# A slot table summed on TensorE, gathers indexed directly, and a weight quantiser moved to the first part of a fused kernel

### What does this kernel compute?

```python
# mixture of experts: E, K, F, C = 64, 8, 192, 128
logits = x @ router_w.T
topk_w, topk_ids = top_k(softmax(logits), K)
topk_w = topk_w / sum(topk_w)
pos = cumsum(onehot(flat_e), axis=0)[arange(N), flat_e] - 1
valid = pos < C
idx = where(valid, flat_e * C + pos, E * C)
x_buf = zeros((E * C + 1, D)).at[idx].set(x[tok])
h = silu(x_buf @ w_gate) * (x_buf @ w_up)
y = h @ w_down
routed = segment_sum(y[idx] * flat_w * valid, tok)
out = routed + silu(x @ sg) * (x @ su) @ ws_down

# bit linear: w_gate, w_up (1024 x 256), w_down (256 x 1024)
scale = 1.0 / clip(mean(abs(w)), 1e-05)
wq = clip(round(w * scale), -1.0, 1.0) / scale
```

### Which lines change?

Routing: instead of a scatter, each chunk builds for each of its two blocks and eight choices a matrix that says which token falls on which slot place (`at_slot`, on VectorE) and a matrix of 64 token numbers and 64 weights that says in which expert (`chosen`, on GpSimd). TensorE multiplies and sums them (16 float32 matmuls of 128 columns a chunk, "tab"), and VectorE adds the result to `slots` in SBUF. The table in device memory, its scatters and its reading back are gone. Experts: the gathers and adds take their indices straight from `idx_all`, and GpSimd's loop is unrolled. The bit layer's weights are loaded one matrix at a time and quantised in the first part's first chunk; two later weight loads and the first experts' weight loads are issued earlier. Eight matmuls with no use for their result stand ahead of the recurrence's loop.

```diff
+        def quantise(n):                      # VectorE, in the first part, once for each of the 3 matrices
+            yield 0.0
+            dve.wait_ge(w_loaded["bit"], n * 16 + 16)
+            V.tensor_reduce(wsum[:, col], wtmp[:], AX.X, ALU.add, apply_absolute_value=True).then_inc(*done("sum"))
+            yield 4.6
+            dve.wait_ge(*PE("sum"))
+            V.tensor_scalar(wsum[:, col], SPX[:, 0:1], 1.0 / (D * INNER), 1e-5, ALU.mult, ALU.max).then_inc(*done("mean"))
...
+            yield 6.0
+            V.tensor_scalar(wtmp[:], wtmp[:], wsc[:, col], ROUND, ALU.mult, ALU.add).then_inc(*done("r"))
+            yield 8.5
+            V.tensor_scalar(wtmp[:], wtmp[:], ROUND, 1.0, ALU.subtract, ALU.min).then_inc(*done("s"))
+            yield 11.0
+            V.tensor_scalar(wq_b[NB_W[n]], wtmp[:], -1.0, None, ALU.max).then_inc(*done("q"))
...
+    Q8_AT = [(24.0, 1.0), (44.0, 1.0), (64.0, 1.0)]
...
+        for _ in range(8):                    # TensorE, ahead of the recurrence's loop
+            keep_busy(bank[4])
         pe.wait_ge(act_s.sem, act_s.all("rec_in"))
...
+                pe.wait_ge(*POOL("aw1"))      # TensorE, end of a routing chunk
+                pe.wait_ge(*DVE("B1"))
+                for b in range(BC):
+                    for k in range(TOPK):
+                        last = nc.tensor.matmul(bk[3][:, 0:2 * NE], at_slot[lane][:, b, k, :], chosen[lane][:, b, k, :],
+                                                start=b == 0 and k == 0, stop=b == BC - 1 and k == TOPK - 1)
+                last.then_inc(*done("tab"))
...
-                for b in range(BC):           # GpSimd, a routing chunk
-                    for k in range(TOPK):
-                        pool.indirect_dma_start(table[:, :], bass.IndirectOffsetOnAxis(ap=slot[lane][:, b, k:k + 1], axis=0),
-                                                rows_w[lane][:, b, k, :], None).then_inc(scattered, 16)
+                for b in range(BC):
+                    pool.wait_ge(*DVE(f"eq{b}"))
+                    nc.gpsimd.tensor_tensor(chosen[lane][:, b, :, 0:NE], same[lane][b][:], over(lg1[lane][:, b, :], TOPK), ALU.mult)
+                    nc.gpsimd.tensor_tensor(chosen[lane][:, b, :, NE:2 * NE], same[lane][b][:], over(gates1[lane][:, b, :], TOPK), ALU.mult)
...
                 for b in range(BC):           # VectorE, a routing chunk
-                    nc.vector.tensor_tensor(same[lane][:], over(key[lane][:, b, :], TOPK), wide(mk[lane][:, b, :], NE), ALU.is_equal)
-                    nc.vector.tensor_tensor(same[lane][:], same[lane][:], over(gates1[lane][:, b, :], TOPK), ALU.mult)
-                    nc.vector.tensor_reduce(weight[lane][:, b, :], same[lane][:], AX.X, ALU.add)
-                dve.wait_ge(slots_free, c + 1)
+                    nc.vector.tensor_tensor(same[lane][b][:], over(key[lane][:, b, :], TOPK), wide(mk[lane][:, b, :], NE), ALU.is_equal)
+                    nc.vector.tensor_tensor(at_slot[lane][:, b], over(C("turned"), TOPK), wide(place_f[lane][:, b, :], P), ALU.is_equal)
...
+                dve.wait_ge(*PE("tab"))
+                nc.vector.tensor_tensor(slots[:].rearrange("p c e -> p (c e)"), bk[3][:, 0:2 * NE], slots[:].rearrange("p c e -> p (c e)"),
+                                        ALU.add).then_inc(*done("tab"))
...
         def gather(pair, par):                # GpSimd, experts
-            for u in range(2):
-                nc.gpsimd.tensor_copy(gidx[:, 2 * par + u:2 * par + u + 1], idx_all[:, bass.ds(2 * pair + u, 1)]).then_inc(gidx_set, 1)
-            pool.wait_ge(gidx_set, 2 * pair + 2)
             for u in range(2):
                 pool.indirect_dma_start(xg[par][:, u, :], None, xn_rows[:, :],
-                                        bass.IndirectOffsetOnAxis(ap=gidx[:, 2 * par + u:2 * par + u + 1], axis=0))
+                                        bass.IndirectOffsetOnAxis(ap=idx_all[:, 2 * pair + u:2 * pair + u + 1], axis=0))
...
-        with pool.Fori(0, NE // RING) as o:
-            for q in QS:
+        for pair in range(NE // 2):
...
             for u in range(2):
                 pool.wait_ge(added[u], 16 * pair + 16)
-            for u in range(2):
-                nc.gpsimd.tensor_copy(sidx[:, u:u + 1], idx_all[:, bass.ds(2 * pair + u, 1)]).then_inc(sidx_set, 1)
-            pool.wait_ge(sidx_set, 2 * pair + 4)
             for u in range(2):
                 pool.wait_ge(act_s.sem, act_s.at("moe_ex", o, f"y{q}{u}"))
-                pool.indirect_dma_start(acc[u][:, :], bass.IndirectOffsetOnAxis(ap=sidx[:, u:u + 1], axis=0), y[q % 2][:, u, :], None,
-                                        compute_op=ALU.add)
+                add_rows(u, 2 * pair + u, y[q % 2][:, u, :])
```

More of the change, by code:

```diff
@@ L49 @@
 }
-CONSTS = [("tri", P), ("tokens", B), ("slot_base", NE), ("spare", B * TOPK), ("late", P)]
+CONSTS = [("tri", P), ("tokens", B), ("slot_base", NE), ("turned", P), ("late", P)]
 COLS = {stage: sum(n for _, n in parts) for stage, parts in LAYOUT.items()}
@@ L315, in own @@
         return tuple(Steps(sem(f"{name}_{engine}_steps")) for engine in ("tensor", "scalar", "vector", "gpsimd"))
-    STREAMS = {st: own(st) for st in ("proj", "attn", "mixed", "spike", "mlstm", "bit", "head", "mqa", "end")}
+    STREAMS = {st: own(st) for st in ("proj", "attn", "mixed", "spike", "quant", "mlstm", "bit", "head", "mqa", "end")}
     def stream(st, pe, act, dve, pool):
@@ L429, in block_program @@
            pool=["b", "e0", "e1", "c0", "c1", "drstd", "rstd"])
-    FRONT = ("proj", "attn", "mixed", "spike")
+    ROUND = 1.5 * 2.0 ** 23
+    KI = INNER // P
+    NB_W = ("wg", "wu", "wd")
+    QAT = 20648
+    wq_b = {n: area(f"q_{n}", [P, KD * INNER], QAT + k * 1024, BF16) for k, n in enumerate(NB_W)}
+    wtmp = area("wtmp", [P, KD * INNER], QAT + 3072)
+    wsum = area("wsum", [P, 3], QAT + 5120)
+    wsc = area("wsc", [P, 3], QAT + 5123)
+    winv = area("winv", [P, 3], QAT + 5126)
+    half_g, half_gu = area("half_g", [P, 1], QAT + 5129), area("half_gu", [P, 1], QAT + 5130)
+    id_b = area("id_b", [P, P], QAT + 5136, BF16)
+    stream("quant", pe=["sum"], act=[], dve=["sum", "mean", "sc", "inv", "r", "s", "q"], pool=[])
+    Q8_AT = [(24.0, 1.0), (44.0, 1.0), (64.0, 1.0)]
+    FRONT = ("proj", "attn", "mixed", "spike", "quant")
     front_stats = {"proj": (bnst[0], mv[0], veps[0]), "mixed": (bnst[1], mv[1], veps[1]), "spike": (bnst4, mv4, veps4)}
@@ L436, in block_program, with matrices, front_chunks @@
     K_AT = [at + TA + 12.0 for at in A_AT]
-    def front_chunks(a, j, m, k):
+    def matrices(work):
+        for n in range(len(NB_W)):
+            yield from timed(work(n), *Q8_AT[n])
+    def front_chunks(a, j, m, k, q=nothing):
         ones_at = [(at, 1.0) for at in A_AT]
-        woven(chunks(m, ones_at), chunks(k, [(at, 1.0) for at in K_AT]), chunks(a, ones_at), chunks(j, ones_at))
+        woven(chunks(m, ones_at), matrices(q), chunks(k, [(at, 1.0) for at in K_AT]), chunks(a, ones_at), chunks(j, ones_at))
     def front_done(eng):
-        for st in FRONT:
+        for st in FRONT[:-1]:
             for s in STREAMS[st]:
@@ L662, in spiking @@
             last.then_inc(*done("dec"))
-        front_chunks(attend, project, mixed, spiking)
+        def quantise(n):
+            yield 3.4
+            pe.wait_ge(*seen_by("quant", n)[2]("sum"))
+            nc.tensor.matmul(SPX[:, 0:1], ones[:], wsum[:, n:n + 1], start=True, stop=True).then_inc(*own_signals("quant", 0)("sum"))
+        front_chunks(attend, project, mixed, spiking, quantise)
     def scaled_rows(dst, c, done):
@@ L1040, in rec_sp @@
         front_done(sp)
+        for name in ("mlstm", "low"):
+            load_weights(sp, name)
         st = "rec_in"
@@ L1300, in block_program @@
     added, acc_read = ([sem(f"{n}_{u}") for u in range(2)] for n in ("routed_rows_added", "routed_sum_read"))
-    slots_free = sem("chunk_scattered")
     y_free = [[sem(f"expert_rows_added_{par}{u}") for u in range(2)] for par in range(2)]
     moe_ready = sem("moe_constants_ready")
-    stage("moe_in", NCH // 2, pe=both(["xT", "lg", "sgu0", "sgu1", "pos", "hsT", "sout"]),
+    stage("moe_in", NCH // 2, pe=both(["xT", "lg", "sgu0", "sgu1", "pos", "hsT", "sout", "tab"]),
           act=both(["prep0", "prep1", "ex", "sg0", "sg1"]),
           dve=both(["xT", "lg", "mx0", "mx1", "nmx", "mr0", "mr1", "pick", "pickb", "em", "sum", "rec", "gates",
-                    ("seen", "seen2"), "far", "fits", "key", "mk0", "mk1", "back", "slot0"]
-                   + [f"{a}{b}" for b in range(BC) for a in ("eq", "ew", "wk")]
-                   + ["hs0", "hs1", ("slot", "tok", "weight"), "hsT", "hsT1", "sres"]), pool=[])
+                    ("seen", "seen2"), "far", "fits", "key", "mk0", "mk1", ("pi", "pa", "pf"), ("ft0", "ft1", "gf"), "hs0", "hs1"]
+                   + [f"{a}{b}" for b in range(BC) for a in ("eq", "B")]
+                   + ["hsT", "hsT1", "sres", "tab"]), pool=both([("at0", "aw0", "at1", "aw1")]))
     QS = range(RING // 2)
```

(78 more changed lines are left out.)

160 lines of the change are left out of this document (66 added, 94 removed).

### What does the profiler show before the change?

One profiled execution on the slowest core, in us unless ns is written; L12 is line 12 of the kernel. 1 busy time (PEld: TensorE's weight loads), 2 busy tenths in 40 slices (PEclk: granted clock), 3 DMA queues, 4 the chain that ended last, 5 costly groups with the idle time before them and its releaser, 6 DMA issues.

```text
span 2301.5 us, 33718 instructions
## 1 busy us (share of the span) xinstructions
PE 1752.2 (76%) x11807; PEld 1293.2 (56%) x11807; DVE 1038.2 (45%) x2915; ACT 718.4 (31%) x2332; POOL 608.0 (26%) x711
## 2 busy tenths in 40 slices
PE   6999999996568998543137777236888888988988
PEld 4777777774455555332125554123567676766866
DVE  2455546554422222644401111335577767766532
ACT  2433333332232222211012222011344344433454
POOL 1222222221000000276666666311021111221110
PEclk9999999997678999676568898655898999999999
DMA  4000000001020000203047777420000000000001
GB/s 188 6 6 1 6 6 6 1 1 38 28 93 1 2 2 2 74 10 92 1 78 204 190 207 191 115 106 16 10 12 17 10 17 9 8 8 3 3 1 36
DMA packets 83311, 103.86 MB, mean 45 GB/s; under 512 B 25824, under 2 KB 71776, under 8 KB 82400
## 3 DMA queue, kind: packets, MB, share of 16 engines
q1 hardware_dynamic: 66320, 84.44, 11.4%
q0 software_dynamic: 16864, 17.71, 4.3%
HBM read 84.56 MB, written 17.76 MB: 44 GB/s over the span
## 4 chain that ended last, share of the span: by engine, by line
PE 54%; DVE 15%; issue 9%; DMA 9%; POOL 7%; ACT 5%; SPq 0%; POOLq 0%; ACTq 0%; DVEq 0%
PE bank L522 4%; PE bank L1095 4%; DMA routed_sum<-space,scatter_rows 4%; POOL slot_table L1531 3%; PE bank L1090 3%; DMA space<-normalised_rows,gather_rows 3%; PE bank L2128 3%; PE bank L515 3%; PE bank L2035 2%; PE bank L2081 2%; PE bank L530 2%; PE bank L630 2%; PE bank L2090 1%; PE bank L604 1%; PE bank L1066 1%
## 5 line engine op out<-in xcount | busy, mean ns | idle before, releaser
L1531 POOL DMA_INDIRECT slot_table<-space x128 | 133.0, 1039 | 90.1 <-issue 39.2
L2333 POOL TENSOR_TENSOR space<-space 128x512 f32<-128x512 f32 x64 | 66.6, 1040 | 325.0 <-DVE space L2599 325.0
L2259 ACT ACTIVATE space<-space 128x128 f32<-128x128 f32 x256 | 99.3, 390 | 113.9 <-DVE space L2595 113.9
L782 POOL TENSOR_TENSOR space<-space 128x512 f32<-128x512 f32 x64 | 66.2, 1040 | 228.4 <-DVE space L885 228.2
L702 ACT ACTIVATE space<-bank,space 128x128 f32<-128x128 f32 x256 | 90.2, 380 | 93.4 <-DVE space L879 93.4
L1584 POOL DMA_INDIRECT routed_sum<-space,scatter_rows x64 | 102.7, 1605 | 44.6 <-POOL scatter_rows L1578 14.0
L1436 PE MATMUL bank<-ident,space 128*128 128x128 f32 x132 | 26.4, 302 | 101.7 <-DMA space<-normalised_rows,gather_rows 101.6
L1226 DVE TENSOR_TENSOR space<-space 128x16 f32<-128x16 f32 x254 | 37.1, 175 | 146.8 <-ACT space L1167 146.8
L1090 PEld LDWEIGHTS bank<-space,w_even 128*64 128x64 f32 x2048 | 70.0, 137 | 55.9 <-DVE space L1226 55.2
L1095 PE MATMUL bank<-zrow 128*128 128x512 bf16 x369 | 101.0, 383 | 0.0
L1715 DVE TENSOR_TENSOR space<-space,bank 128x192 f32<-128x192 f32 x64 | 22.7, 355 | 164.8 <-ACT space L1504 164.8
(11 more groups left out here) (389 smaller groups left out, 4357.3 us busy)
## 6 DMA issues: line engine op xcount, KB each, us to landing
space<-in_w_gate_up SPq DMA_DIRECT2D x32, 768.0 KB, 4.7
space<-in_w_down SPq DMA_DIRECT2D x32, 256.0 KB, 5.1
ctxT<-in_ctxT SPq DMA_DIRECT2D x24, 256.0 KB, 2.8
w_even<-in_w_mqa SPq DMA_DIRECT2D x1, 5380.0 KB, 16.9
routed_sum<-zrow SPq DMA_DIRECT2D x2, 2176.0 KB, 11.6
space<-in_w_down SPq DMA_DIRECT2D x32, 128.0 KB, 5.5
space<-routed_sum SPq DMA_DIRECT2D x16, 256.0 KB, 3.5
w_odd<-in_w_spike SPq DMA_DIRECT2D x1, 3253.0 KB, 18.9
```

What stands on the lines that cost most here:

```text
L1531: pool.indirect_dma_start(table[:, :], bass.IndirectOffsetOnAxis(ap=slot[lane][:, b, k:k + 1], axis=0), rows_w[lane][:, b, k, :], None).th ...
L2259: last = nc.scalar.activation(prob4[:, t % 4, j, :], masked[:, t % 2, j, :], ACT.Exp, bias=sm4[:, 0, t % 4, j:j + 1], accum_out=sm4[:, 1, ...
```

### How fast was the old version?

| | |
|---|---|
| time, median of 3 runs (lowest to highest) | 2293.84 us (2287.07 to 2301.08) |
| the profiled execution's own time; its span | 2303.53 us; 2301.5 us |
| busy share of the span: PE, DVE, ACT, POOL | 76%, 45%, 31%, 26% |

### What happened to the run time?

Change in run time: -3.2%.

The kernel after takes 2223.24 us (median of 4 runs, 2216.68 to 2228.7); the kernel before took 2297.46 us in the same comparison (median of 4 runs, 2287.07 to 2308.59). The ratio is 0.9675, with a 95% interval of 0.962 to 0.973: 74 us, or 3.2%, are gained. The profiled execution has a span of 2223.7 us, against 2301.5 us.

A forecast was written before the change was run, and what follows sets the result against it. It took GpSimd's scatters to hold routing, GpSimd to pace the experts and TensorE to bind the first part. Gains of 47 + 42 - 5 = 84 us gave 2210 us, between 2168 and 2252.

The forecast's parts named there:

- Routing: Router to first expert matmul: 90 us of scatter waits and table reading go, new table work comes; about 47 us gained.
- Experts: Expert stage: GpSimd sets the pace, 285 us for 32 pairs; without index copies 42 us gained.
- the tail: Behind VectorE's routing loop: the last chunk's 28 us of scatters and about 6 us of table reading go.
- the loop itself: Routing loop: VectorE's 55.9 us of waits go; 32 us of TensorE passes and about 11 us of compares and waits come.
- TensorE's table matmuls: Routing: 32 float32 passes a chunk at 0.125 us, 4 us a chunk; 32 us on the path in all.
- The quantiser in the scatters' shadow: End of routing: VectorE's quantiser ran beside the last scatters, so its leaving brings nothing more.
- the 7.6 us taken for a pair of experts: Expert stage: a pair falls from 8.9 us to 7.6 us, since TensorE, DMA engines and adds still limit it.
- The copies' price: Expert stage: index copies take 28.4 us and gathers wait 28.6 us for them, 57 us; not all comes back.
- the DMA engines, 71% busy: Expert stage: named, with TensorE's 6.6 us a pair and the adds, as why not all 57 us come back.
- First part: Up to the recurrence's inputs, bound by TensorE (132.6 of 140 us): the quantiser's passes on VectorE cost about 5 us.
- late evictions: First part: three reductions of 2.3 us and nine shorter passes delay VectorE's evictions, costing about 5 us.
- The eight filling matmuls: Ahead of the recurrence's loop: they stand in a wait and change about nothing.

### Why the prediction came out, and where its terms were off

The main cause of the measured gain is that GpSimd's scatters, which built the slot table, and the table's reading back are gone. With the table alone summed on TensorE the kernel took 2242.8 us against 2287.93 us, 45 of the 74 us, and the stretch from the first router matmul to the first expert matmul (routing) took 177.2 us instead of 231.7 us; in the kernel after, with the quantiser gone from it too, it takes 159.2 us.

The total was forecast at 84 us gained, and 74 us came. Three terms of the sum were mis-sized, and the errors nearly cancelled: routing gave 25.5 us more than forecast, the experts 22.1 us less and the first part 5.5 us less. That the total came so near was luck.

- **Routing: 47 us forecast, 72.5 us measured.** The step that was mis-sized is the tail. The forecast counted one chunk's 16 scatters, 28 us, and 6 us of table reading as what stood behind VectorE's loop, 34 us. The loop's last add ended at 1124.6 us and the last scatter landed at 1168.8 us: part of the last-but-one chunk's scatters and all of the last chunk's were still to come, because GpSimd ran behind VectorE. With the table's reading back, 57.9 us lay between the loop and the first expert matmul, where 7.7 us lie now: 50.2 us. For the loop itself the forecast was 55.9 us of waits gone against 43 us of new work, 13 us; it came to 22.3 us. TensorE's table matmuls were sized well: 32 passes in 3.7 us a chunk, where 4 us were forecast. VectorE waits 24.6 us for them in all, where 32 us were taken, so part of them overlaps other work.
- **The quantiser in the scatters' shadow: right, and the shadow is gone.** The quantiser ran on VectorE while the last scatters were still going, so the forecast gave its leaving no worth in routing. Moved to the first part alone, it took only 3.6 us off the old routing stretch (228.1 us), and the kernel took 2310.31 us against 2290.64 us. Put back behind the new routing, it makes that stretch 17.3 us longer (176.5 us). A step that is worth nothing while another covers it is worth its length once the cover is taken away.
- **Experts: 42 us forecast, 19.9 us measured.** The step that failed is the 7.6 us taken for a pair of experts once GpSimd's index copies are gone: the pair takes 8.2 us (263.8 us for 32). The copies' price was read rightly. With nearly all later weight loads left out, direct indices make the stage 54 us shorter (272.6 us to 218.5 us), near the 57 us of copies and waits that the trace of before shows. With the loads streaming the same edit is worth 18.6 us (282.4 us to 263.8 us). GpSimd's slack was given to other waits: while weights stream in, gathers land after up to 6.9 us instead of 3.1 us, TensorE waits 42.4 us for them, its clock stays at 0.87 of full, and the adds wait for the rows that come out late. This limit was there before the change (gathers landing after up to 6.5 us, 53.0 us of waits, the same clock) and lay just under GpSimd's pace. The forecast named the DMA engines, 71% busy, as a limit and took too little off for it. How the 45 us that the loads cost divide among late gathers, the clock and the adds was not tried.
- **First part: 5 us forecast, 10.5 us measured.** The direction was right: the stretch takes 624.9 to 626.8 us in the five kernels with the quantiser in it and 614.3 to 615.3 us in the three without. The step that failed is that only late evictions were counted, VectorE's reads of TensorE's results that come after the quantiser's passes. TensorE's waits grew more through GpSimd. They stand here for 20 to 160 us of the span (who waits for whom, us in total, times, longest), before and after; the first load of weights (`in_w_attn`) is waited for in both:

```profile
PE bank L511 <- DMA w_even<-in_w_attn: 7.7, 1, 7.7
PE bank L566 <- POOL space L782: 3.7, 4, 1.3
...
PE bank L515 <- DVE space L861: 0.3, 1, 0.3
```

```profile
PE bank L592 <- POOL space L813: 8.1, 8, 2.6
PE bank L537 <- DMA w_even<-in_w_attn: 7.5, 1, 7.5
PE bank L541 <- DVE space L892: 1.5, 1, 1.5
```

  Beside the quantiser's passes GpSimd's multiply of 128x512 takes up to 2.0 us where it takes 1.04 us everywhere in the first part of before. The wait for it grew by 4.4 us; the wait for VectorE's eviction grew from 0.3 to 1.5 us. A further 2.75 us lie at the very end of the stretch: TensorE's wait before the first input matmul of the recurrence is 6.43 us instead of 3.68 us. The recurrence's first input load takes longer there, before and after (start, duration):

```profile
607.06 3.12 DMA ctxT<-in_ctxT
```

```profile
614.98 5.03 DMA ctxT<-in_ctxT
```

  The kernel after issues two later weight loads just ahead of it, to which the forecast gave no time. They were never moved without the quantiser, so that they delay it is read from the order of the issues and not tried. Some 2 us of the 10.5 us were not traced to a wait.
- **The eight filling matmuls: nothing forecast, nothing measured.** The recurrence's loop, ahead of which they stand, takes 170.4 us without them and with them (from 735.2 us before, from 746.1 us after).

### What carries over to other kernels?

What a slow side engine costs is read from where its queue of work ends, and not only from its waits inside the loop: find the last scatter's landing, the last instruction of the engine that feeds it, and count the time between. When one of two parallel tails is cut, the other comes to light with its whole length, so price it as it will be then. A serial engine that is made faster gives back only what the transfers beside it allow: taking out GpSimd's index copies was worth 54 us with most of the expert weights' loads left out and 18.6 us with them streaming.

### What did the runs show of the hardware?

GpSimd's work stood still while VectorE ran a row of instructions with two inputs in SBUF. In routing of after, from two views in order of time, first VectorE, then GpSimd:

```profile
1093.46 1.22 DVE L1735 TENSOR_TENSOR w_even<-shape_consts,space 128x1024 f32<-128x1024 f32 x1
1094.59 1.22 DVE L1735 TENSOR_TENSOR space<-shape_consts,space 128x1024 f32<-128x1024 f32 x1
1095.73 1.29 DVE L1733 TENSOR_TENSOR space<-space 128x512 f32<-128x512 f32 x2
1096.93 1.22 DVE L1735 TENSOR_TENSOR w_even<-shape_consts,space 128x1024 f32<-128x1024 f32 x1
1098.07 1.22 DVE L1735 TENSOR_TENSOR space<-shape_consts,space 128x1024 f32<-128x1024 f32 x1
1099.20 0.75 DVE L1738 COPY space<-bank 128x256 f32<-128x256 f32 x2
```

```profile
1093.12 7.29 POOL L1596 TENSOR_TENSOR w_even<-space 128x512 f32<-128x512 f32 x1 [20.00 <-DVE space L1733]
1100.37 1.26 POOL L1597 TENSOR_TENSOR w_even<-space 128x512 f32<-128x512 f32 x1
```

The first multiply takes 7.29 us and ends at 1100.41 us, 1.12 us after VectorE's last compare (1099.29 us); the next of the same shape takes 1.26 us. It thus has about its own length left when the compares end, and VectorE's copies out of PSUM, TensorE's result memory (from 1099.20 us), do not seem to hold it. The first multiply takes 7.29 us in three of the four pairs of chunks. The Trainium skill, on the page "SBUF — State Buffer", section "Who interferes with whom", says that a VectorE instruction with two SBUF inputs contends with a GpSimd instruction that reads SBUF, and that the one that comes second waits for the whole instruction. The trace agrees, and here the wait lasted over six such VectorE instructions in a row, not one. In the kernel before the scatters show the like beside the quantiser's TENSOR_SCALAR passes (1132.5 to 1144.2 us):

```profile
1131.96 0.96 POOL L1531 DMA_INDIRECT slot_table<-space  x1 [0.30 <-issue]
1133.22 2.10 POOL L1531 DMA_INDIRECT slot_table<-space  x1 [0.30 <-issue]
1135.62 2.28 POOL L1531 DMA_INDIRECT slot_table<-space  x1 [0.30 <-issue]
1138.21 2.22 POOL L1531 DMA_INDIRECT slot_table<-space  x1 [0.30 <-issue]
```

A scatter takes 2.10 to 2.28 us there, against 0.96 us ahead of it. With the quantiser alone moved to the first part, every scatter behind VectorE's loop takes 0.95 to 0.97 us. The four slow scatters (the fourth, at 1140.7 us, takes 2.28 us) make 5.0 us more in sum, enough for the 3.6 us by which routing fell in that run. The same page of the Trainium skill, section "SBUF: two separate sides", says that GpSimd cannot write a DMA's descriptors while VectorE runs an instruction in a two-port mode. The rows fit it if the quantiser's passes run in such a mode, which no row shows.

The stage that works out the recurrence's inputs runs at one of two paces, whatever the change. In before, and in the kernel after with the quantiser put back behind routing, the stretch from 625 to 640 us (its length, then busy time and count of PE, PEld, DVE, ACT, POOL, granted clock, DMA share, GB/s):

```profile
625.00:640.00 15.00, 9.74 (x32) 7.82 (x32) 6.92 (x14) 4.23 (x9) 0.00 (x0) 0.77 0.11 35
```

```profile
625.00:640.00 15.00, 8.16 (x39) 6.92 (x40) 7.19 (x15) 6.26 (x11) 0.00 (x0) 0.99 0.11 35
```

Both come out of an idle time of TensorE of 11.96 us and start at the lower of the two clocks, 1.2 GHz. The second is back at 2.4 GHz for the second group of matmuls (its first four take 1.13 us), the first only in the midst of it (2.07 us), and the next turn repeats it. The recurrence stretch takes 323.6 to 324.3 us in three of the eight profiled kernels and 335.5 to 337.0 us in five, with the quantiser in the first part and without it. These 12 us are as much as the 12.9 us that putting the quantiser back costs in the other stretches up to the experts' end, so its worth has to be read by stretches. What decides between the two paces stays open.
